# A transposed key table, and the loads, batches and lists at both ends of a windowed attention

## What was changed

In `attention`, `wt` changes its layout from (table row, image row y, column x) to (table row, x, y): a transpose writes 32 neighbouring elements instead of elements 128 bytes apart, and GpSimd reads `wt` with that stride instead. The widening of the second query table moves into the middle of the first head's transposes. In `window` the two opening blocks become part of the pipeline's block: the sums are loaded and inverted first, three tiles are loaded ahead of most weights, each load has a semaphore that its first user waits for, and the memory rows are copied in step 2. The batches are 8, 8, 8, 4 and 4 tiles instead of four of 8; the scatters of a batch are spread over the steps of the next one. The list of the experts' tiles is made in `window`, behind the last batch's indices. In `experts` the first token tile is loaded behind the first weights instead of behind four, two of four weight splits come behind the first token split, and ScalarE runs one Gelu on one element per partition ahead.

```diff
@@ attention
-        wt = s.sb("wt", [P, SPAN, HH, WW])
+        wt = s.sb("wt", [P, SPAN, WW, HH])
...
-                                           wt[:, 0, 0:k, :], ALU.add)
+                                           wt[:, 0, :, 0:k].rearrange("p x y -> p y x"), ALU.add)
...
-                                           wt[:, SPAN - 1, a:HH, :], ALU.add)
+                                           wt[:, SPAN - 1, :, a:HH].rearrange("p x y -> p y x"), ALU.add)
...
-                    near = wt[:].rearrange("p r y x -> p (r y) x")[:, r * HH + a:r * HH + a + (b - a - 1) * (HH + 1) + 1:HH + 1, :]
+                    near = wt[:, r, :, a]
+                    near = bass.AP(tensor=near.tensor, offset=near.offset, ap=[list(near.ap[0]), [WW * HH + 1, b - a], [HH, WW]])
...
-                    dve.transpose(wt[:, :, :, x], ps[:, x % 2, 1, 0:SPAN * WW].rearrange("p (r x) -> p r x", x=WW)
+                    dve.transpose(wt[:, :, x, :], ps[:, x % 2, 1, 0:SPAN * WW].rearrange("p (r x) -> p r x", x=WW)
...
-                dve.wait_ge(second_in, 32)
-                widen(ext_second, tab_second, 1.0, second_set)
                 for x in range(WW):
                     turn_keys(0, x)
+                    if x == WW // 2:
+                        dve.wait_ge(second_in, 32)
+                        widen(ext_second, tab_second, 1.0, second_set)
...
@@ window
-    BT = N // P
-    NBAT = NTT // BT
+    IMG = N // P
+    SIZES = [8, 8, 8, 4, 4]
+    NBAT, BT = len(SIZES), max(SIZES)
+    START = [sum(SIZES[:k]) for k in range(NBAT)]
+    TILES = ROUTED_TILES
+    tile_e, tile_b, own = plan
     OS, XS, VS, RS = 3, 13, 8, 12
-    CHOOSE, PLACE = 16 + BT, 6
-    LOADS = 14 + 2 * CT
+    CHOOSE, PLACE = 16, 6
...
-        with nc.Block() as block:
-            @block.vector
-            def _(dve):
-                dve.memset(wqk[:].rearrange("p t a h e -> p (t a h e)"), 0.0).then_inc(zer, 1)
...
-                dve.wait_ge(rec_in, 16)
-                dve.reciprocal(srow[:], srow[:]).then_inc(rec_set, 1)
...
-                sp.dma_start(srow[:], ssum.rearrange("h (a f) -> (h a) f", a=P // HEADS)).then_inc(rec_in, 16)
-                load(wp0[:], w_proj0.rearrange("(t p) n -> p t n", p=P))
-                load(wv[:], qkv_w[:, 2 * C:3 * C].rearrange("(t p) n -> p t n", p=P))
...
-                sp.wait_ge(rec_set, 1)
-                sp.dma_start(srec.rearrange("h (a f) -> (h a) f", a=P // HEADS), srow[:]).then_inc(rec_out, 16)
-                sp.wait_ge(zer, 5)
-                for t in range(CT):
-                    for a in range(2):
-                        load(wqk[:, t, a, :, 0:HD], qkv_w[t * P:(t + 1) * P, a * C:(a + 1) * C].rearrange("p (h d) -> p h d", d=HD))
...
-                sp.wait_ge(wl, 16 * LOADS)
-                sp.wait_ge(rec_out, 16)
-
-        with nc.Block() as block:
-            @block.scalar
-            def _(act):
-                for i in range(1, 2 * GT):
-                    act.activation(kb[:, i // GT, i % GT, :, 0:MEM], kb[:, 0, 0, :, 0:MEM], ACT.Copy)
-
-            @block.vector
-            def _(dve):
-                for i in range(1, VS):
-                    dve.tensor_copy(vp[0:MEM, i], vp[0:MEM, 0])
...
+        scatters = {}
+        for k in range(NBAT - 1):
+            first, n = START[k] + SIZES[k] + G_AT, SIZES[k + 1]
+            for t in range(START[k], START[k] + SIZES[k]):
+                scatters.setdefault(first + (t - START[k]) * n // SIZES[k], []).append(t)
...
+                sp.dma_start(srow[:], ssum.rearrange("h (a f) -> (h a) f", a=P // HEADS)).then_inc(rec_in, 16)
+                sp.dma_start(wp0[:], w_proj0.rearrange("(t p) n -> p t n", p=P)).then_inc(w0_in, 16)
+                for k, b in enumerate((b_proj0, qkv_b[2 * C:3 * C], proj_b)):
+                    sp.dma_start(brow[:, k], b.rearrange("(o n) -> o n", o=1).broadcast_to([P, C])).then_inc(row_in, 16)
+                sp.wait_ge(rec_set, 1)
+                sp.dma_start(srec.rearrange("h (a f) -> (h a) f", a=P // HEADS), srow[:]).then_inc(rec_out, 16)
+                sp.wait_ge(rec_out, 16)
                 for t in range(OS):
                     load_tile(t)
+                sp.dma_start(wv[:], qkv_w[:, 2 * C:3 * C].rearrange("(t p) n -> p t n", p=P)).then_inc(wv_in, 16)
+                for t in range(CT):
+                    for a in range(2):
+                        sp.dma_start(wqk[:, t, a, :, 0:HD], qkv_w[t * P:(t + 1) * P, a * C:(a + 1) * C].rearrange(
+                            "p (h d) -> p h d", d=HD)).then_inc(wqk_in, 16)
+                sp.wait_ge(zer, 6)
+                for odd in range(2):
+                    sp.dma_start(bqk[ROWS[odd]], qkb[odd]).then_inc(bq_in, 16)
+                    sp.dma_start(kb[ROWS[odd], 0, 0, :, 0:MEM], mem_t.rearrange("d (t s) k -> s d t k", s=2)[odd]).then_inc(mem_in, 16)
+                    sp.dma_start(wp1[ROWS[odd]], proj_w.rearrange("(t s p) n -> s p t n", s=2, p=HD)[odd]).then_inc(w1_in, 16)
+                sp.dma_start(vp[0:MEM, 0], mem).then_inc(mem_in, 16)
+                sp.dma_start(gw[:], gate_w.rearrange("(t p) n -> p t n", p=P)).then_inc(gate_in, 16)
+                sp.dma_start(gb[:], gate_b.rearrange("(o n) -> o n", o=1).broadcast_to([P, EXPERTS])).then_inc(gate_in, 16)
...
+                sp.wait_ge(listed, 1)
...
-                    t = i - G_AT - BT
-                    if 0 <= t < NTT:
+                    for t in scatters.get(i, ()):
                         scatter(t)
...
-                for t in range(STEPS - G_AT - BT, NTT):
+                for t in range(START[NBAT - 1], NTT):
...
+                    if t == 0:
+                        pe.wait_ge(w0_in, 16)
...
-                    for t in range(k * BT, (k + 1) * BT):
-                        step(dve.tensor_tensor(ms[:, t + 1], ms[:, t], m[:, t - k * BT], ALU.add))
...
+                    for t in range(size):
+                        step(dve.tensor_tensor(ms[:, START[k] + t + 1], ms[:, START[k] + t], m[:, t], ALU.add))
...
+                def memory_rows():
+                    dve.wait_ge(mem_in, 48)
+                    for i in range(1, VS):
+                        dve.tensor_copy(vp[0:MEM, i], vp[0:MEM, 0])
+                    dve.wait_ge(bq_in, 32)
+                    dve.tensor_scalar(bqk[:, 0], bqk[:, 0], SCALE, None, ALU.mult).then_inc(bq_set, 1)
+                    dve.wait_ge(row_in, 48)
+                    dve.wait_ge(gate_in, 32)
+                    dve.wait_ge(msk, 5)
+                    dve.wait_ge(made, 6)
+
+                dve.wait_ge(rec_in, 16)
+                dve.reciprocal(srow[:], srow[:]).then_inc(rec_set, 1)
+                dve.memset(wqk[:].rearrange("p t a h e -> p (t a h) e")[:, :, HD:64], 0.0).then_inc(zer, 1)
+                dve.memset(wp1[:].rearrange("p t c -> p (t c)"), 0.0).then_inc(zer, 1)
+                dve.memset(bqk[:].rearrange("p a h -> p (a h)"), 0.0).then_inc(zer, 1)
+                dve.memset(kb[:, 0, 0].rearrange("p h k -> p (h k)"), 0.0).then_inc(zer, 1)
+                dve.memset(vp[:, 0], 0.0).then_inc(zer, 1)
+                dve.memset(yt[:].rearrange("p h n -> p (h n)"), 0.0).then_inc(zer, 1)
+                scale_out(0)
+                for i in range(STEPS):
+                    u = 2 * (i - S_AT)
...
+                    if i == 2:
+                        memory_rows()
...
+                    if batch_at(i) is not None:
+                        place(batch_at(i))
+                list_tiles()
...
+                    if i == 2:
+                        act.wait_ge(mem_in, 48)
+                        for k in range(1, 2 * GT):
+                            act.activation(kb[:, k // GT, k % GT, :, 0:MEM], kb[:, 0, 0, :, 0:MEM], ACT.Copy)
...
@@ experts
-                sp.wait_ge(listed, 2)
-                for j in range(SRING):
-                    load_weights(j)
-                load_tile(0)
+                load_weights(0)
+                load_tile(0)
+                for j in range(1, SRING):
+                    load_weights(j)
...
+                act.activation(hs[:, 0, 0:1], ident[:, 0:1], ACT.Gelu)
...
-                for j in range(AHEAD):
-                    split_w(j)
+                split_w(0)
+                split_w(1)
                 gate_tile(0)
                 for c in range(CT):
                     split_x(0, c)
+                for j in range(2, AHEAD):
+                    split_w(j)
...
```

More of the change, by code:

```diff
@@ L967, in window @@
         idx = s.sb("idx", [P, NTT, 2], U32)
+        count_i = s.sb("count_i", [P, 32], I32)
+        count = s.sb("count", [P, 32])
+        counts = s.sb("counts", [P, EXPERTS])
+        steps = s.sb("steps", [P, 8])
+        te = s.sb("te", [P, EXPERTS + 1])
+        cx = s.sb("cx", [P, EXPERTS + 1])
+        over = s.sb("over", [P, EXPERTS, 8])
+        ge = s.sb("ge", [P, TILES, EXPERTS + 1])
+        blk = s.sb("blk", [P, 3, TILES])
         m0 = s.ps("m0", [P, 512])
@@ L974, in window @@
         ptr = s.ps("ptr", [P, 2, 4, P])
```

(157 more changed lines are left out.)

153 lines of the change are left out of this document (18 added, 135 removed).

## The computation

```python
# layer 0, 8 heads, d = 48; idx = clipped (dy, dx), 15 x 15 entries
attn = einsum(q * scale, k) + sk[idx] + sq[idx].T       # sk = q.table_k, sq = (k * scale).table_q
attn = softmax(attn)
out = attn @ v + einsum(wsum(attn, idx), table_v)
x = x + out @ w_proj + b_proj
# layer 1
t = t + window_attention(layernorm(t))                  # 64 memory rows, window 64
s = softmax(layernorm(t) @ gate_w + gate_b); keep the top 2 of 4 experts, renormalize
t = t + sum_e gate_e * (gelu(ln @ w1[e] + b1[e]) @ w2[e] + b2[e])
```

## Where the time went without the edit

| | before |
|---|---|
| time, median of 3 runs | 3713.12 us (3711.99 to 3714.22) |
| profiled execution, its own time | 3717.65 us |
| its span | 3715.7 us |
| busy: PE, DVE, ACT, POOL | 3333.4, 1990.7, 1529.2, 1504.4 us |
| first transpose into `wt` starts; the last | 229.6; 1705.2 us |
| attention's last VectorE operation starts; ends | 1887.74; 1889.93 us |
| `window`: first operation; first matmul | 1896.35; 1925.95 us |
| `window`: last index set; first of its last 16 transfers | 2650.17; 2650.45 us |
| `experts`: list starts; ends; first matmul | 2678.48; 2683.48; 2696.22 us |

### One profiled run, no edit

The page is one execution under the profiler, slowest core; times in us unless marked ns, Lnnn a source line. Parts: engine busy times, 40 slices in busy tenths (PEclk is TensorE's granted clock), DMA queues, the critical chain, the costliest instruction groups (busy, mean ns, idle before and its releaser), DMA issues. The chain is left out here.

```text
span 3715.7 us, 68375 instructions
## 1 busy us (share of the span) xinstructions
PE 3333.4 (90%) x25798; PEld 2462.5 (66%) x25798; DVE 1990.7 (54%) x3694; ACT 1529.2 (41%) x3147; POOL 1504.4 (40%) x1269
## 2 busy tenths in 40 slices
PE   5968989898989899999949999999499999999998
PEld 4834656566656565666634665566388888888887
DVE  5143666666666766665633444434355555555554
ACT  2125646464655655543613554455222222222221
POOL 0003535252524353533512333444445555555554
PEclk9976999999999999997969999999799999999999
DMA  4357373545445373633331011111244445444542
GB/s 163 127 161 199 101 183 112 154 135 148 137 146 142 136 166 109 167 78 80 89 70 35 27 33 40 48 37 38 96 128 124 124 113 137 124 124 113 137 128 64
DMA packets 344740, 415.66 MB, mean 112 GB/s; under 512 B 87240, under 2 KB 307640, under 8 KB 339824
## 3 DMA queue, kind: packets, MB, share of 16 engines
q1 hardware_dynamic: 329376, 383.50, 36.1%
q0 software_dynamic: 15040, 27.80, 4.0%
HBM read 287.92 MB, written 151.95 MB: 118 GB/s over the span
## 5 line engine op out<-in xcount | busy, mean ns | idle before, releaser
L1722 POOL TENSOR_TENSOR wr<-stage,wr 128x768 fp32r<-128x768 f32 x228 | 432.2, 1946 | 447.5 <-DVE wr L1868 447.5
L1774 PE MATMUL pd<-wr,hr 128*128 128x384 f32 x2736 | 518.0, 337 | 11.1 <-DVE yo L1889 11.1
L1762 PE MATMUL pu<-xb,wr 128*128 128x512 f32 x2052 | 517.3, 396 | 1.4 <-DVE xb L1881 1.4
L717 POOL TENSOR_TENSOR pr<-ug,wt 128x768 f32<-128x768 f32 (+5 forms) x192 | 200.3, 1043 | 782.2 <-DMA ug<-us 378.6
L1774 PEld LDWEIGHTS pd<-wr,hr 128*128 128x128 f32 x2736 | 485.1, 188 | 36.1 <-issue 18.0
L1762 PEld LDWEIGHTS pu<-xb,wr 128*128 128x128 f32 x2052 | 379.8, 188 | 72.0 <-DVE xb L1881 1.8
L1814 ACT ACTIVATE hs<-pu,b1e 128x512 f32<-128x512 f32 x228 | 157.5, 691 | 654.4 <-PE pu L1762 654.4
L870 ACT ACTIVATE pt<-ptp 128x512 f32<-128x512 f32 x512 | 275.0, 588 | 364.0 <-PE ptp L611 363.7
L755 DVE CUSTOM_DVE_ANT_0 pr<-ps_s,pr 128x1024 f32<-128x1024 f32 x256 | 313.0, 1224 | 187.2 <-PE ps_s L598 178.4
L1903 DVE CAST hr<-hs 128x512 fp32r<-128x512 f32 x228 | 177.2, 777 | 329.7 <-ACT hs L1814 329.6
L713 POOL TENSOR_TENSOR pr<-ug,wt 128x32 f32<-128x32 f32 (+5 forms) x192 | 200.4, 1044 | 374.7 <-PE rtp L626 372.2
(11 more groups left out here) (231 smaller groups left out, 5504.1 us busy)
## 6 DMA issues: line engine op xcount, KB each, us to landing
stage<-in_w SPq DMA_DIRECT2D x456, 192.0 KB, 2.6
ug<-us SPq DMA_DIRECT2D x1024, 60.0 KB, 2.1
us<-kk SPq DMA_DIRECT2D x96, 480.0 KB, 2.5
xg<-blank SPq DMA_DIRECT2D x132, 196.0 KB, 3.0
tvx<-tve SPq DMA_DIRECT2D x120, 192.0 KB, 3.3
xr<-xg SPq DMA_DIRECT2D x19, 784.0 KB, 4.4
qg<-qs SPq DMA_DIRECT2D x128, 96.0 KB, 2.8
us<-pt SPq DMA_DIRECT2D x16, 480.0 KB, 2.6
```

The costliest lines, as they stand in the source:

```text
L1722: pool.tensor_tensor(wr[:, LO, j % WRING], stage[:, j % SRING], wr[:, HI, j % WRING].bitcast(F32), ALU.subtract).then_inc(w_lo, 1)
L1762: mm = pe.matmul(pu[:, j % RING, :], wr[:, a, j % WRING, c, :], xb[:, i % 2, b, c, :], start=(n == 0), stop=(n == 3 * CT - 1))
L1774: mm = pe.matmul(pd[:, t, 0:C], hr[:, a, j % RING, t * P:(t + 1) * P], wr[:, b, j % WRING, CT:2 * CT, :], start=(q == 0 and n == 0), stop= ...
```

## Expected

It took TensorE and VectorE alternating in the heads' opening phases, and unhidden work at the window's start and end, as the bounds. Terms: 22 - 4 + 16 + 20 - 3 = 51 us off, 3662 us, range 3625 to 3698.

## Timing with the edit

New time over old: 0.9847, so faster.

The kernel takes 3656.72 us after the change (3646.46 to 3663.14), against 3712.55 us before: a ratio of 0.9847, with a 95% interval of 0.9821 to 0.9872. Run again, unchanged, beside new runs of the kernel before, it took 3652.61 us: 0.9829 (0.9816 to 0.9842). That is 56 and 62 us faster. The profiled executions are 71 us apart (spans of 3715.7 and 3644.7 us); of before it was one of the slower runs, of after the fastest.

What follows compares the result with a forecast made beforehand.

Steps and rivals of the forecast that it cites:

- the attention 18 us: In the attention: 22 us off for shorter transposes in the heads' opening phases, less 4 us for GpSimd's strided reads.
- the ends 33 us: 16 us off at the window's start and 20 us ahead of the experts, less 3 us given back.
- 22 us for the phases: Heads' opening phases: transposes at about 0.6 us remove most of TensorE's 27.6 us wait; eight last transposes end sooner.
- 0.4 us per head for the last transpose: At each of eight heads, the last transpose, which GpSimd's first build waits for, ends 0.4 us sooner.
- 4 us against GpSimd's slower reads: At the heads' starts, GpSimd's strided reads of the key table give back perhaps 4 us.
- 16 us at the window's start: Sums first and three tiles ahead of most weights: first matmul some 13 us after the block's start, 16 us off.
- 20 us ahead of the experts: Fewer last transfers (10 us), the list moved beside them (5 us) and an earlier token load: first matmul 20 us sooner.
- 3 us were to be given back for the fifth batch and the copies inside the loop: In the window's pipeline, the fifth batch and the copies moved inside the loop cost 3 us.
- The way to slower: GpSimd's three additions double to 5.3 us per image row and pace the attention: 3727 us without transpose gain; slower 0.08.

## Looking back

### Why the prediction was right in the time and partly wrong in its terms

**The main cause.** About half of the gain comes from the attention and half from the two ends of the windowed attention: 42 and 29 us in one trace of the kernel after, 35 and 34 in another. Each head of the attention opens with a phase in which TensorE makes products, column by column, into two PSUM slots, and VectorE transposes them into the key table. These transposes became shorter, 680 instead of 998 ns, because each writes neighbouring elements, and a phase went from 38.3 to about 33.6 us, near the 31 us that TensorE's products take. In the trace with this layout alone the attention ended 26 us sooner, and the kernel took 0.9937 (0.992 to 0.9953) of the time before. With the widening of the second query table moved as well, the attention ended 35 to 42 us sooner in four traces. At the ends the work that ran with no product beside it became shorter: the first product of the window came 10.1 us into its block instead of 29.6, and the experts' first product 26.0 us behind the last index instead of 46.0. With the ends alone the kernel took 0.9903 (0.9886 to 0.9919) of the time before.

**The total.** 3662 us was forecast, 51 us less, and 3656.72 and 3652.61 us were measured in two sets of runs, 56 and 62 us less. The two traces of the kernel after show 71 and 70 us less. The forecast gave the attention 18 us, and in these traces it ended 42 and 35 us sooner; it gave the ends 33 us, and they gave 29 and 34. So half of the sum was right and half much too small. That the measured times came within 5 and 9 us of the forecast is luck in part: the runs gained less than the traces, and why is not shown.

**The transposes: the mechanism held, the size was too small.** The prediction took 22 us for the phases: "most", about 19, of the 27.6 us that the page before names as TensorE's wait for the transposes, and 0.4 us at each of eight heads' ends. The phases of heads 1 to 7 became 26 to 31 us shorter in the five traces with the new layout, so the whole of that wait was the better size. A phase is a loop over two PSUM slots; its step was 2.37 us per two columns before and 2.06 us after, and 16 times that difference is 5 us per head. The length of the phase gives the bound: it was 38.3 us, with 32.1 us of products and 31.3 us of VectorE's work in it, so 6.2 us could go at most, and 4.7 went. The transpose itself took 998 ns when it wrote elements 128 bytes apart and 680 ns when it wrote them side by side. The Trainium skill, "SBUF — State Buffer", section "Door 1: The DMA port swizzle", says that accesses which leave a 16-byte line each time lose bandwidth; these two durations agree with it.

**The ends of the heads: a term that was off the path.** The prediction also booked 0.4 us per head for the last transpose, on the ground that GpSimd's first addition waits for it, and 4 us against GpSimd's slower reads there. Neither is on the path in the heads behind the first. Timeline before, behind the last transpose of head 4's phase:

```profile
1099.02 1.82 POOL L717 TENSOR_TENSOR pr<-ug,wt 128x768 f32<-128x768 f32 x1 [47.55 <-DVE wt L748]
...
1100.80 0.73 POOL L722 TENSOR_TENSOR pr<-ug,wt 128x256 f32<-128x256 f32 x1
...
1104.62 8.10 PE L659 MATMUL rtp<-rt,tvx 128*48 128x64 f32 x128
...
1112.65 1.95 PE L598 MATMUL ps_s<-kk,qg 48*32 48x512 f32 x32
```

GpSimd has built the first row at 1101.5 us, and the scores that it is added to start at 1112.65, behind the table products of the head before. There are 11 us to spare, and 11 again in the trace after, where the same two additions take 3.1 instead of 2.5 us. In the first head VectorE did wait for GpSimd's rows, 7.8 us before and 8.5 after.

**The moved widening: missing from the sum.** The prediction had no term for it. In the trace before, VectorE waited 13.6 us for the load of the second head's queries and table ahead of the first transpose, though only a later phase uses them, and TensorE stood for 8.9 us:

```profile
228.72 0.38 DVE L730 TENSOR_SCALAR rt<-rt 48x225 f32<-48x225 f32 x1 [13.61 <-DMA rt<-qs]
...
229.55 1.76 DVE L748 STREAM_TRANSPOSE wt<-ps_s 128x480 f32<-128x480 f32 x2
...
230.65 1.14 PE L576 MATMUL ps_s<-rt 48*128 48x480 f32 x1 [8.88 <-DVE wt L748]
```

The first transpose after:

```profile
220.26 0.68 DVE L749 STREAM_TRANSPOSE wt<-ps_s 128x480 f32<-128x480 f32 x1 [5.03 <-PE ps_s L579]
```

With the widening moved the first transpose starts at 220.3 us instead of 229.6, and the first phase ends 7.8 us sooner. With the layout alone, and the widening in its old place, the transpose started at 229.7 us and the phase ended when it did before.

**The ends: right, with a larger price inside.** 16 us at the window's start were forecast and 19.5 measured, 20 us ahead of the experts and 20.0 measured. 3 us were to be given back for the fifth batch and the copies inside the loop; it was 10.8 us in one trace of the kernel after and 5.3 in the other. Of these 6.1 and 2.7 us lie in the window's pipeline, from its first product to the last index. There the extra batch is chosen on VectorE among the last steps while ScalarE waits 4.9 us for its next scores: behind the last tile's first product the pipeline takes 187.0 to 187.4 us in three traces with five batches, and 182.6 to 182.9 in five traces with four. So the batch costs 4.1 to 4.8 us; the rest of the difference between the two traces is not traced to the change. In the experts the second weight split, in VectorE's order ahead of the first token split, waits for a load that now queues behind the token tile, so the first product lost 2.6 us (2.0 in the other trace) of what its tokens had gained. The batches of four are still worth their price: with four batches of eight the way from the last index to the experts' first product was 10 us longer, and the stretch behind the attention 4 to 9 us. Of the 20 us there, 10 are thus the transfers; the other 10 come from the list and the order of the loads together, which were not run apart.

**The way to slower did not open.** Should strided reads double GpSimd's additions to 5.3 us per image row, the prediction said, they would pace the attention. They grew by a fifth, from 2.66 to 3.23 us per row (682 and 827 us over 256 rows), and the row takes about 5.2 us. With GpSimd's strided reads alone, and VectorE writing as before, the kernel took 1.0005 (0.9996 to 1.0015) of the time. Its attention ended at 1889.2 us, where it ended at 1889.9 before, so the 4 us that the prediction took off for these reads don't show either. The Trainium skill, "GPSIMD Engine Reference", section "Performance pitfalls for Q7 kernels", gives half as much again for a kernel's reads at steps over 8 bytes. These additions read two operands, one of them with the stride, and the runs show 21% for them; the measurement decides.

**What stays open.** By the two traces of the kernel after the change is worth 71 and 70 us, by the medians 56 and 62. The runs of a kernel with the changed parts spread by 7 to 17 us, those of before by 3 us in the first set and by 8 and 12 in later ones. In four traces the end of the attention goes with the time at the lower granted clock: it ended at 1847.7 us with 129.7 us at 1.2 GHz, and at 1854.6 us with 146.8. What the longer runs lost was not profiled. At the window's start the sums' place and the order of the loads were not run apart.

### What to carry to other kernels

Where two engines pass a pair of buffers back and forth and are about equally busy, measure the length of the loop and set it against each engine's work in it: the difference is the most that a shorter step can give. Do not discount the wait that the profile names without a reason; here 19 of 27.6 us were booked and 26 to 31 came. When a stride has to lie on one side of a table, give it to the engine that waits anyway; ask where its result is first needed before booking its cost. At the seam of two stages look for the work that no product runs beside, load first what the first product needs, and check that an operation which has nothing to do with it does not stand ahead of it in an engine's order.

### What the runs showed of the hardware

- A 32x32 stream transpose of 128x480 fp32 from PSUM took 998 ns when it wrote elements 128 bytes apart and 680 ns when it wrote neighbours.
- GpSimd's additions with one operand at a stride of 128 bytes took a fifth longer, 827 instead of 682 us in sum over 640 of them; those of 128x768 that open a head took 2222 instead of 1819 ns in the mean.
- Indirect transfers issued in a row left GpSimd 1.27 us apart, 0.96 us each and 0.30 us between them: from the last index to the end of the last one it took 20.2 us for 16 and 10.1 us for 8.
